# Narrow low-rank output products of a fused feed-forward block: issued for four tiles of f together instead of two

## The chip, the cores and the metric

The kernel runs on one core of one Trainium2 chip. The metric is the device time of one execution in microseconds (us); less is better. Three executions of the kernel before gave 2041.22, 2043.50 and 2044.27 us, median 2043.5 us. The profiled execution took 2042.64 us.

## The reference

The input `x` is 64 images of 128 x 512 (float32). Four residual blocks follow one another, each of the form `x = x + block(x)`:

1. a rigid warp of every image (rotation and shift, four-tap interpolation);
2. a feed-forward block with a shared low-rank correction and a low-rank correction by expert, one expert for each image;
3. an attention-like pooling over the 128 rows with one of three masks;
4. an adapter chosen by language, with a layer norm.

The change lies in block 2, with D = 512, F = 2048, rank 16 and 8 experts:

```python
hidden_i  = x @ wi.T + 2*(x @ common_wi_a.T) @ common_wi_b.T + 2*(x @ Wi_a[e].T) @ Wi_b[e].T
hidden_i  = relu(hidden_i)
hidden_o  = hidden_i @ wo.T + 2*(hidden_i @ common_wo_a.T) @ common_wo_b.T
hidden_o += 2 * (hidden_i @ Wo_a[e].T) @ Wo_b[e].T          # the low-rank output path
```

`hidden_i @ Wo_a[e].T` contracts F = 2048 down to 16 numbers for each row of the image. These are the narrow low-rank output products.

## The kernel before, in words

The engines run hand-written programs, ordered by semaphores alone; the order of the lines is the order of the queue of each engine. After a setup of some 130 us (weights transposed, common corrections folded into `wiT` and `woT`), a loop of bodies runs over pairs of images: there are NP = 32 pairs, and in body i TensorE (PE) does the feed-forward block of pair i, the pooling and adapter of pair i-1 (`steps`), and at its end the transposes of pair i+1. VectorE (DVE) meanwhile warps pair i+1, and so does GpSimd (POOL) with the gathers that the warp of the pair after it needs. ScalarE (ACT) evicts hidden tiles and does the exponentials and moments. Where 32-bit data would be needed, values are held as a high and a low half in float16, and a product takes three matmuls (`PARTS`).

Inside a body, PE goes through the 16 tiles f of 128 hidden columns. `up_main(f)` and `up_low(f)` (lines 1535 and 1542) make tile f; ACT evicts it and writes its high half (lines 1358 and 1360); DVE writes the low halves of two tiles at a time into `hidden_parts` (`hidden_low(g)`, line 995, tiles 2g and 2g+1) and counts `hidden_ready`. The ring `hidden_parts` holds 8 tiles (RING). `down(f)` comes LAG = 6 tiles later: six matmuls of 512 columns (line 1573), three for each of the two images, and, for every second f, the narrow products (line 1566) of tiles f and f+1. For each tile these are four matmuls of 128 columns with 32 weight columns: image k (two) by half hs (two), and each of the four writes a strip of its own, 32 rows of `low_ps`. So a group now is 8 narrow matmuls, two for each strip, and a body has 8 groups, at f = 0, 2, ..., 14.

The end of a body on PE is, in this order: `down(10)`, `down(11)`, the transposes `x1_T(0)` (line 1391, they wait for DVE's `add_warp(0)`, line 963), `adapter_out(1)` (lines 1520 and 1522, it waits for DVE's `adapted(0)`, line 1031), `down(12)`, `x1_T(1)` (it waits for `add_warp(1)`), `down(13)` to `down(15)`. The next body begins with `down_low` (line 1551), the narrow input products (line 1586, 24 matmuls with 32 weight columns, in two strips), `up_main(0)`, half of `up_main(1)`, and `up_low(0)`, which waits for DVE's `low_i_part` (line 977).

On DVE the matching stretch is: `adapted(0)` (line 1031), `hidden_low(7)` (line 995), the rest of the warp, `add_warp(1)` (line 963), `x1T_low(0)` (line 1001), some products, `adapted(1)`, `x1T_low(1)` (line 1001), `centre`, `low_o_part` (line 985), products, and in the next body `residual` (line 968) and `low_i_part` (line 977). `x1T_low(k)` waits for ACT's copy of what `x1_T(k)` wrote.

POOL's gather for a pair (line 607, then eight indirect DMAs at line 611) starts for the first image when DVE has read the window before (`win_used`); DVE's `products(0, 0, 4, w + 1)` near the end of the body (line 900) waits for its landing.

Of the kernel before, what the change touches and what calls it, by code (L numbers as in the profile page):

```python
# [11 lines left out]
FT = F // 128  # L12
# [51 lines left out]
def build(nc, x, fside, angle, tok_expert, tok_prompt, tok_lang, wi, wo, cwi_a, cwi_b, cwo_a, cwo_b,  # L64
# [4 lines left out]
    with ctx:  # L69
# [3 lines left out]
        def sem(name):  # L73
            return ctx.enter_context(nc.semaphore(name))
# [166 lines left out]
        hidden_ready = sem("hidden_ready")  # L241
# [39 lines left out]
        def ge(eng, s, n):  # L281

            if not isinstance(n, int) or n > 0:
                eng.wait_ge(s, n)
# [1100 lines left out]
        def _(pe):  # L1385
# [11 lines left out]
            def images(k):  # L1397

                return slice(k * T, (k + 1) * T)
# [3 lines left out]
            for n, (kind, j) in enumerate(jobs):  # L1403
# [33 lines left out]
                else:  # L1437
                    r, f = j
# [10 lines left out]
            def body(i, q):  # L1449
# [103 lines left out]

                def down(f):

                    pe.wait_ge(hidden_ready, i * (FT // 2) + (f // 2 + 1))
                    if f == 0:
                        ge(pe, x2_ready, i * 2)
                        pe.wait_ge(expert_oa_in, i * 32 + 32)
                    first = (f == 0)  # L1560
                    if f % 2 == 0:
                        for g in (f, f + 1):
                            for k, hs in itertools.product(range(2), range(2)):
                                at = (k * FT + g) * 2 * R
                                rows = slice(k * 64 + hs * 32, k * 64 + hs * 32 + 32)
                                low = t.matmul(low_ps[rows, images(k)], oa_now[:, at:at + 2 * R],  # L1566
                                               hidden_parts[:, hs, g % RING, k * T:(k + 1) * T],
                                               start=(g == 0), stop=(g == FT - 1))
                        if g == FT - 1:
                            low.then_inc(low_o_ps, 1)  # L1570
                    for k in range(2):
                        for n, (hs, ws) in enumerate(PARTS):
                            last = t.matmul(down_ps[k][:, :], hidden_parts[:, hs, f % RING, k * T:(k + 1) * T], woT[:, ws, f, :],  # L1573
                                            start=(first and n == 0), stop=False)
                    last.then_inc(down_done, 1)
# [18 lines left out]
                for f in range(2, FT):  # L1594
                    if ffn:
                        up_main(f)
                        up_low(f)
                        if f >= LAG:
                            down(f - LAG)
                    if tail:  # L1600
                        for step in steps.get(f, []):
                            step[0](*step[1:])
# [7 lines left out]
                if ffn:  # L1610
                    for f in range(FT - LAG, FT - LAG + 2):
                        down(f)
# [4 lines left out]
                if ffn:  # L1617
                    down(FT - LAG + 2)
# [32 lines left out]
```

## Time and profile before

| | |
|---|---|
| median of three executions | 2043.5 us |
| profiled execution | 2042.64 us |
| span of the profile, first to last instruction | 2041.0 us |
| PE busy | 1941.8 us (95%) |
| DVE busy | 1833.9 us (90%) |
| ACT busy | 1012.4 us (50%) |
| POOL busy | 1022.7 us (50%) |
| mean granted TensorE clock | 0.984 of full speed |
| narrow products, line 1566 | 2048 matmuls |

The span is what the profile covers; the execution's own time is 1.6 us more. A row of a timeline gives the start in us from the span's start, the time from the start of the first to the end of the last instruction of the row, the engine, the line, what is written from what, the shapes, and how many instructions were merged in it; in brackets the idle time just before it and what ended that. Matmuls overlap: the next one starts before the one before has ended, so prices are read from start to start.

### The profile page before, as it was taken

Reading aid. Unit: us, or ns where it says so; the run is one execution under the profiler, and the core shown is the slowest. Engines: PE = TensorE matmul, PEld = TensorE weight load, DVE = VectorE, ACT = ScalarE, POOL = GpSimd, SP = SyncE. Lnnn points to the kernel's source line nnn. Section 1 sums busy time; section 2 is a strip of 40 time slices with the busy share of each in tenths; the row PEclk is TensorE's granted clock in tenths of the full one; section 3 lists DMA queues with packets and bytes.
Section 4 is the critical chain, followed back from the end, with each engine's and each line's share of the span. In section 5 each row is a group of like instructions: output and inputs, shape, how many; then the busy total and the mean of one; then the engine's idle time right before and its main releaser. Section 6 shows DMA issues by size and latency. Waiting matters only on the chain.

```text
span 2041.0 us, 51990 instructions
## 1 busy us (share of the span) xinstructions
PE 1941.8 (95%) x15166; PEld 1303.3 (64%) x15166; DVE 1833.9 (90%) x6410; ACT 1012.4 (50%) x2676; POOL 1022.7 (50%) x1066
## 2 busy tenths in 40 slices
PE   4559999999999999999999999999999999999996
PEld 2336667666666676666666666666676666666763
DVE  8889999999999999999999999999999999999932
ACT  2434545555555455555545555555455555554533
POOL 5314474666454564544774645654544664765101
PEclk9779999999999999999999999999999999999998
DMA  9965565665567556655665665556656655663222
GB/s 219 253 190 141 129 144 142 155 159 148 137 155 165 147 142 160 153 144 136 162 149 154 141 168 140 139 145 171 147 145 151 159 149 135 152 163 120 77 81 72
DMA packets 340309, 302.98 MB, mean 148 GB/s; under 512 B 186562, under 2 KB 264460, under 8 KB 339642
## 3 DMA queue, kind: packets, MB, share of 16 engines
q1 hardware_dynamic: 294234, 184.03, 35.6%
q0 software_dynamic: 42624, 109.35, 21.9%
q10 hardware_dynamic: 3168, 6.29, 1.0%
q8 instruction: 121, 1.98, 0.4%
q14 instruction: 162, 1.33, 0.2%
HBM read 273.71 MB, written 65.70 MB: 166 GB/s over the span
## 4 chain that ended last, share of the span: by engine, by line
PE 65%; DVE 12%; DMA 6%; issue 6%; POOL 6%; ACT 3%; DVEq 2%; SPq 0%; POOLq 0%; ACTq 0%
PE bank L1573 25%; PE bank L1535 22%; POOL work L611 5%; DMA work<-strips,gather_now 4%; PE bank L1391 3%; DVE work L900 2%; PE bank L1467 2%; PE bank L1566 2%; DVE experts L900 2%; PE bank L1510 2%; PE bank L1520 2%; PE bank L1493 2%; PE bank L1542 2%; DVEq L879 1%; PE bank L1586 1%
## 5 line engine op out<-in xcount | busy, mean ns | idle before, releaser
L611 POOL DMA_INDIRECT work<-strips,gather_now x512 | 784.0, 1531 | 155.0 <-issue 135.2
L1535 PE MATMUL bank<-x1T,wiT 128*128 128x256 f16 x6144 | 757.3, 273 | 6.2 <-ACT hidden_parts L1360 6.2
L1573 PE MATMUL bank<-woT,hidden_parts 128*128 128x512 f16 x3072 | 738.7, 380 | 0.0
L1535 PEld LDWEIGHTS bank<-x1T,wiT 128*128 128x128 f16 x6144 | 598.1, 98 | 143.2 <-issue 45.8
L1573 PEld LDWEIGHTS bank<-woT,hidden_parts 128*128 128x128 f16 x3072 | 279.7, 98 | 287.9
L1358 ACT ACTIVATE hidden<-bank 128x256 f32<-128x256 f32 x512 | 196.4, 384 | 477.9 <-PE bank L1542 444.3
L900 DVE TENSOR_TENSOR work<-work 128x72 f32<-128x72 f32 x2112 | 387.3, 284 | 43.3 <-DMA work<-strips,gather_now 31.9
L900 DVE TENSOR_TENSOR experts<-work 128x72 f32<-128x72 f32 x1984 | 359.4, 283 | 0.5
L607 POOL TENSOR_TENSOR gather_now<-group_now,no_offset 128x8 int32<-128x8 int32 x64 | 28.5, 445 | 429.9 <-DVE experts L900 372.8
L995 DVE TENSOR_TENSOR hidden_parts<-hidden,hidden_parts 128x512 f16<-128x512 f32 x256 | 175.1, 684 | 22.0 <-ACT hidden_parts L1360 21.9
L1360 ACT ACTIVATE hidden_parts<-bank 128x256 f16<-128x256 f32 x512 | 193.9, 379 | 0.0
L627 POOL TENSOR_TENSOR newton<-rstd 128x2 f32<-128x2 f32 x96 | 26.6, 277 | 295.6 <-DVE rstd L1052 290.6
L917 DVE TENSOR_TENSOR work<-work 128x768 f32<-128x768 f32 x132 | 126.3, 957 | 23.3 <-DVE y L1038 19.8
L1542 PE MATMUL bank<-low_i,experts 128*128 128x256 f16 x512 | 140.1, 274 | 4.5 <-DVE low_i L977 4.5
L917 DVE TENSOR_TENSOR experts<-experts 128x768 f32<-128x768 f32 x124 | 118.2, 953 | 1.1
L1279 ACT ACTIVATE xT<-bank 128x512 f32<-128x512 f32 x128 | 76.9, 601 | 82.6 <-PE bank L1391 82.6
L640 POOL DMA_DIRECT2D x<-in_L_cond_beta_dram x64 | 61.7, 1054 | 102.9 <-DVE y L1031 102.5
L853 DVE TENSOR_TENSOR work<-group_now,frac_pix 128x256 f32<-128x256 f32 x256 | 96.2, 417 | 0.5 <-DMA offs<-offs_dram 0.3
L1374 ACT ACTIVATE x1T<-bank 128x512 f16<-128x512 f32 x64 | 38.0, 593 | 110.9 <-PE bank L1391 110.9
L1247 ACT ACTIVATE work<-work,one 128x512 f32<-128x512 f32 x128 | 91.3, 713 | 0.0
L1244 ACT ACTIVATE work<-work 128x512 f32<-128x512 f32 x128 | 80.3, 628 | 7.1 <-DVE work L853 6.4
L1566 PEld LDWEIGHTS bank<-hidden_parts,experts 128*32 128x32 f16 x2048 | 30.8, 94 | 80.8 <-issue 72.6
(207 smaller groups left out, 2449.5 us busy)
## 6 DMA issues: line engine op xcount, KB each, us to landing
strips<-in_x_dram SPq DMA_DIRECT2D x64, 532.0 KB
lw<-in_L_cond_W_dram SPq DMA_DIRECT2D x128, 256.0 KB, 4.8
xs<-in_x_dram SPq DMA_DIRECT2D x64, 256.0 KB, 3.0
experts<-ib_dram SPq DMA_DIRECT2D x64, 256.0 KB
gamma_b<-in_L_cond_gamma_dram SPq DMA_DIRECT2D x64, 256.0 KB, 5.5
x<-in_L_cond_beta_dram POOLq DMA_DIRECT2D x64, 256.0 KB, 5.4
out_dram<-y SPq DMA_DIRECT2D x64, 256.0 KB, 2.1
work<-strips,gather_now POOLq DMA_INDIRECT x512
```

What stands on the lines that cost most here:

```text
L611: g.indirect_dma_start(out=win[:, k, gi, :], out_offset=None, in_=first_half if isinstance(a, int) and a == 0 else flat, in_offset=bass.In ...
L853: v.tensor_tensor(tap_rows[:, ax, 0, m].rearrange("p (j g i) -> p j g i", g=NG, i=GP), fg.unsqueeze(1).unsqueeze(3).broadcast_to([128, GP ...
L900: last = v.tensor_tensor(into[:, :, :, j, :, row].rearrange("p a b g -> p g b a"), seen, wx.unsqueeze(2).broadcast_to([128, NG, TAPS, TAPS ...
L917: at_step[half] = signal(v.tensor_tensor(taps_of[:, 0], taps_of[:, 0], taps_of[:, b], ALU.add))
L995: v.tensor_tensor(hidden_parts[:, 1, f % RING:f % RING + 2, :], hidden[:, f % 4:f % 4 + 2, :], hidden_parts[:, 0, f % RING:f % RING + 2, : ...
L1244: s.activation(mid, before, ACT.Abs).then_inc(hat_mid, 1)
L1247: s.activation(mid, mid, ACT.Identity, scale=-1.0, bias=one[:, 0:1])
L1358: s.activation(hidden[:, f % 4, :], up_ps[f % 2][:, 0:2 * T], ACT.Relu, scale=1.0 / W_UP)
L1360: s.activation(hidden_parts[:, 0, f % RING, :], up_ps[f % 2][:, 0:2 * T], ACT.Relu, scale=1.0 / W_UP).then_inc(hidden_hi, 1)
L1535: t.matmul(b[:, 0:2 * T], wiT[:, ws, m, tile(f)], x1T[:, xs_, m, :], start=(m == 0 and ws + xs_ == 0), stop=False)
L1542: t.matmul(up_ps[f % 2][:, 0:2 * T], ewibT[:, tile(f)], low_i[:, :], start=False, stop=True).then_inc(up_done, 1)
L1573: last = t.matmul(down_ps[k][:, :], hidden_parts[:, hs, f % RING, k * T:(k + 1) * T], woT[:, ws, f, :], start=(first and n == 0), stop=False)
```

## The change

`down(f)` issues the narrow products at f = 0, 4, 8 and 12, for four tiles each time, instead of at every second f for two tiles. It waits on `hidden_ready` only there, and for two tiles more than it issued the wide matmuls for: at f it needs the low halves of tiles up to f+3. The count of matmuls is the same, and the wide matmuls of `down(f)` stay where they are. `low_o_ps`, which tells ACT that the narrow sums are complete, is now incremented in `down(12)`, where the narrow products of tile 15 are, instead of in `down(14)`.

```diff
                 def down(f):
 
-                    pe.wait_ge(hidden_ready, i * (FT // 2) + (f // 2 + 1))
+                    if f % 4 == 0:
+                        pe.wait_ge(hidden_ready, i * (FT // 2) + (f // 2 + 2))
                     if f == 0:
                         ge(pe, x2_ready, i * 2)
                         pe.wait_ge(expert_oa_in, i * 32 + 32)
                     first = (f == 0)
-                    if f % 2 == 0:
-                        for g in (f, f + 1):
+                    if f % 4 == 0:
+                        for g in range(f, f + 4):
                             for k, hs in itertools.product(range(2), range(2)):
                                 at = (k * FT + g) * 2 * R
                                 rows = slice(k * 64 + hs * 32, k * 64 + hs * 32 + 32)
```

## Rows read from the trace of the kernel before

**Rows 1.** The page: busy time of PE, and the chain that ended last, by engine.

```profile
PE 1941.8 (95%) x15166; PEld 1303.3 (64%) x15166; DVE 1833.9 (90%) x6410; ACT 1012.4 (50%) x2676; POOL 1022.7 (50%) x1066
...
PE 65%; DVE 12%; DMA 6%; issue 6%; POOL 6%; ACT 3%; DVEq 2%; SPq 0%; POOLq 0%; ACTq 0%
```

**Rows 2.** Timeline of PE in one body, up to the next body's first line 1542.

```profile
1541.76 0.27 PE L1542 MATMUL bank<-low_i,experts 128*128 128x256 f16 x1
...
1576.26 0.27 PE L1542 MATMUL bank<-low_i,experts 128*128 128x256 f16 x1
1576.37 1.46 PE L1573 MATMUL bank<-woT,hidden_parts 128*128 128x512 f16 x6
1577.66 1.05 PE L1510 MATMUL bank<-xT,lw 128*128 128x128 f32 x8
...
1579.87 0.27 PE L1542 MATMUL bank<-low_i,experts 128*128 128x256 f16 x1
1580.07 0.30 PE L1566 MATMUL bank<-hidden_parts,experts 128*32 128x128 f16 x8
1580.30 1.47 PE L1573 MATMUL bank<-woT,hidden_parts 128*128 128x512 f16 x6
1581.60 1.05 PE L1510 MATMUL bank<-xT,lw 128*128 128x128 f32 x8
...
1592.35 0.60 PE L1391 MATMUL bank<-ident,xs 128*128 128x128 f32 x4
...
1597.53 0.85 PE L1586 MATMUL bank<-x1T,experts 128*32 128x128 f16 x24
...
1600.29 0.27 PE L1542 MATMUL bank<-low_i,experts 128*128 128x256 f16 x1
```

**Rows 3.** The narrow products' lines over the span: count, duration min/median/max ns, starts.

```profile
L1566 PE MATMUL bank<-hidden_parts,experts x2048: 219/224/232, 151.0 to 2004.1; 128*32 128x128 f16 x187
...
L1586 PE MATMUL bank<-x1T,experts x768: 219/219/314, 131.1 to 1950.3; 128*32 128x128 f16 x192
```

**Rows 4.** Timeline of DVE at the end of the same body.

```profile
1586.40 0.68 DVE L995 TENSOR_TENSOR hidden_parts<-hidden,hidden_parts 128x512 f16<-128x512 f32 x1
...
1590.48 0.69 DVE L1001 SCALAR_TENSOR_TENSOR x1T<-bank,x1T 128x512 f16<-128x512 f32 x1 [0.89 <-ACT x1T L1374]
...
1593.62 0.69 DVE L1001 SCALAR_TENSOR_TENSOR x1T<-bank,x1T 128x512 f16<-128x512 f32 x1 [1.21 <-ACT x1T L1374]
...
1599.34 0.60 DVE L977 SCALAR_TENSOR_TENSOR low_i<-bank,low_i 32x128 f16<-32x128 f32 x2
```

**Rows 5.** DVE's waits over the span: us in total, times, longest us.

```profile
DVE x1T L1001 <- ACT x1T L1374: 41.9, 39, 1.9
DVE work L900 <- DMA work<-strips,gather_now: 31.9, 11, 3.1
```

**Rows 6.** Timeline of POOL: a gather of this body, and of the next.

```profile
1556.30 0.21 POOL L607 TENSOR_TENSOR gather_now<-group_now,no_offset 128x8 int32<-128x8 int32 x1 [5.38 <-DVE experts L900]
...
1558.71 1.24 POOL L611 DMA_INDIRECT work<-strips,gather_now  x1 [0.30 <-issue]
...
1614.82 0.20 POOL L607 TENSOR_TENSOR gather_now<-group_now,no_offset 128x8 int32<-128x8 int32 x1 [5.41 <-DVE experts L900]
...
1617.22 6.43 POOL L611 DMA_INDIRECT work<-strips,gather_now  x1 [0.30 <-issue]
...
1631.27 8.44 POOL L611 DMA_INDIRECT work<-strips,gather_now  x1 [0.31 <-issue]
```

**Rows 7.** The end of that next body: timeline of PE, and of DVE.

```profile
1649.34 0.29 PE L1566 MATMUL bank<-hidden_parts,experts 128*32 128x128 f16 x8
...
1659.18 0.28 PE L1542 MATMUL bank<-low_i,experts 128*128 128x256 f16 x1
...
1647.85 0.68 DVE L995 TENSOR_TENSOR hidden_parts<-hidden,hidden_parts 128x512 f16<-128x512 f32 x1
...
1658.52 0.60 DVE L977 SCALAR_TENSOR_TENSOR low_i<-bank,low_i 32x128 f16<-32x128 f32 x2
```

## Prediction, made before the kernel ran

> **What bounds the kernel now.** I read the page first. PE is busy for 95% of the span, and most of the chain that ended last runs through PE, but not all: DVE, POOL and a DMA hold stretches of it [rows 1]. So I looked at single bodies and asked which engine waits for which at their ends.
>
> An ordinary body is 58.53 us long, from one first `up_low` (line 1542) to the next [rows 2]. PE waits for almost nothing in it. DVE waits twice, 0.89 and 1.21 us, both times for ACT's copy of transposes that PE made late in the body [rows 4]. So DVE's own work is about 58.5 - 2.1 = 56.4 us, PE sets the pace, and what PE saves counts, up to some 2 us a body.
>
> In 11 bodies another wait shows on DVE: 31.9 us in total, 2.9 us each, for the landing of POOL's gather [rows 5]. There the second and the last indirect DMA of the gather hold POOL for 6.43 and 8.44 us, where the second took 1.24 us in the body before [rows 6]. This takes all of DVE's 2.1 us and more. That body was 1659.18 - 1600.29 = 58.89 us long on PE [rows 2, 7], and from one `low_i_part` to the next, on DVE, 1658.52 - 1599.34 = 59.18 us [rows 4, 7]. In such bodies DVE sets the end. As a check over the whole loop: 31 bodies lie between the first start of line 1586 and the last group of it, which starts about 0.6 us before the last start shown, so 1950.3 - 0.6 - 131.1 = 1818.6 us [rows 3]; 31 times 58.53 is 1814.4, and the rest, 4.2 us, is 0.38 us for each of the 11 late bodies.
>
> **What a group of narrow products costs now.** From `up_low` to wide matmuls without a group between them takes 1576.37 - 1576.26 = 0.11 us; with a group between, the narrow ones start 1580.07 - 1579.87 = 0.20 us after it, so 0.09 us goes on entering. From the first narrow matmul to the first wide one is 0.23 us. The six wide matmuls then take 1.30 us to the next start instead of 1.29, which is 0.01 more [rows 2]. Sum: 0.33 us a group, of which the streaming of data is the small part: the eight matmuls span 0.30 us and each lasts 0.224 us [rows 2, 3], so the last starts only 0.07 us after the first. The rest is getting into the narrow shape and out of it.
>
> **What a group of 16 costs.** The trace of before has no such group. Each strip gets four matmuls instead of two, so two more rounds. The nearest row is line 1586: 24 narrow matmuls, 12 in each of two strips, span 0.85 us with 0.219 us for one [rows 2, 3], so 11 steps take 0.63 us and a round 0.057 us. Two more rounds: 0.11 us, and a merged group costs 0.33 + 0.11 = 0.44 us. Bounds: if further rounds came as close together as the matmuls of one round, they would add nothing and a group would cost 0.33; if each further round waited until the one before had ended, it would add 0.224 us, and the group would cost 0.78. I take 0.44, because line 1586 has the same shape of matmul and keeps its pace over 12 rounds.
>
> One merge then saves 2 x 0.33 - 0.44 = 0.22 us. 2048 matmuls in groups of 8 are 256 groups, so there are 128 merges: 28.2 us of PE time, 0.88 us a body.
>
> **The edits that I cost at nothing.** (1) The wait for tiles f+2 and f+3. It bites nowhere if DVE's `hidden_low(f/2+1)` is done before PE gets there. The tightest place is `down(12)`, which now needs `hidden_low(7)`. In the ordinary body that ended at 1586.40 + 0.68 = 1587.1, ahead of even the transposes of the second image at 1592.35, and `down(12)` comes about 1.5 us before those [rows 2, 4]. In the late body it ended at 1648.53, and the narrow group of `down(12)` started at 1649.34: 0.81 us to spare [rows 7]. This does not shrink to nothing when PE gets faster, because `adapter_out(1)`, just ahead of `down(12)`, waits for `adapted(0)`, and `hidden_low(7)` is DVE's next instruction after it. Without that cover it would cost up to the 0.7 us by which PE arrives earlier, in late bodies alone, where DVE sets the end anyway. Behind the waiting instruction stand `x1_T(1)` and the last wide matmuls. (2) The waits that go away at odd f and at f = 2, 6, 10, 14: they were met long before. (3) `low_o_ps` comes one group earlier; ACT and DVE read it behind other work in their order, so it starts nothing earlier, and the queue of ACT has slack. (4) Weights of the narrow products, ring slots and DMAs: the same loads, and `hidden_parts` tiles are released by the wide matmuls as before.
>
> **Where part of the gain is lost.** First, in an ordinary body: `low_i_part` ends at 1599.94 and `up_low(0)` starts 0.35 us later [rows 2, 4]; in the late body the distance is 0.06 us [rows 7], which is the hand-over itself, so 0.29 us is spare. DVE's way there begins at its second wait for transposes, `x1_T(1)`. On PE's way from there to `up_low(0)` one whole group is removed (that of f = 14, 0.33 us), since its matmuls move in front of `x1_T(1)`. 0.33 - 0.29 = 0.04 us comes back as a wait of `up_low(0)`. An ordinary body gains 0.88 - 0.04 = 0.84 us.
>
> Second, the late bodies. DVE's 59.18 us does not depend on PE. Now the late body starts with 0.29 us of spare distance and uses it up, which is why PE shows 58.89. After the change there is no such reserve, so the body takes 59.18: nothing is gained and up to 0.29 us is lost.
>
> Sum, with 11 late bodies of 32: 21 x 0.84 - 11 x 0.29 = 17.6 - 3.2 = 14.4 us. The profiled execution took 2042.6 us, so 2028.2; it lies 0.9 us below the median. I forecast **2028 us**.
>
> **Rivals.**
>
> *The whole 28 us arrive* (2043.5 - 28.2 = 2015 us). This needs the late bodies to become rare. Against it: the second indirect DMA starts 2.41 us after the gather's first instruction when it is quick and 2.40 when it is slow [rows 6], so nothing that PE does sets which of them comes.
>
> *The gathers are late more often, and the kernel gets slower.* Each further late body costs 59.18 - 57.69 = 1.5 us, so 14.4 / 1.5, about 10 more (21 in all), end the gain; with all 30 bodies that have gathers it would be 2028 + 19 x 1.5 = 2056 us. For it: DVE waits less after the change, so POOL finds fewer gaps. The Trainium skill ("SBUF — State Buffer", section "SBUF: two separate sides") says that a DVE instruction in a two-port mode locks GpSimd out, so that descriptors of its DMAs cannot be written; by that, denser work on DVE would make more late gathers. Against it: both stalls lie in stretches where DVE runs without a gap already, and the waits that shrink (rows 4) come after them, at the end of the body.
>
> *No change to be seen* (2039.4 to 2047.6 us; 0.2% is about what a measurement of this kernel can tell). It takes 18 to 21 late bodies, or a merged group nearer 0.6 us, the gain half lost.
>
> *The rounds run one after the other.* At 0.78 us a merged group costs 0.12 us more than two groups now, 0.48 us a body, about 2043.5 + 21 x 0.48 = 2054 us; it decides above 0.66 us a group. The second round of today's groups starts within 0.07 us of the first, far inside its 0.224 us, and line 1586 repeats that eleven times [rows 2, 3]. The Trainium skill ("TensorE: Matmul & The Clock Gate", section "The mechanism") has weight loads overlap running matmuls only where the row group differs; all narrow ones here use all 128 rows, so by it the rounds would run one after the other, as in this rival. The trace disagrees for two rounds and, at line 1586, for twelve.
>
> **How the numbers follow.** My forecast with 4 to 18 late bodies: 0.73; that gives 2028 - 7 x 1.5 = 2017 to 2028 + 7 x 1.5 = 2038. The bounds of the group's price lie at either side of it: at 0.33 us an ordinary body gains 0.44 us more, 21 x 0.44 = 9 us, 2019. All 28 us: 0.06. No change: 0.11. Late gathers decide: 0.07. Serial rounds: 0.03. So faster 0.79, within 0.2% 0.11, slower 0.10. The range 2017 to 2038 leaves out the rivals and a tail.
>
> **What would show it.** Line 1566 in 128 groups of 16, about 0.41 us each, and the first wide matmul 0.34 us after the first narrow one. Ordinary bodies of 57.7 us and late ones of 59.1 to 59.2. DVE's wait before `x1T_low(0)` gone or nearly so and the one before `x1T_low(1)` still about 1.2 us; its wait for gathers still 2.9 us a time. A small wait of `up_low(0)` for `low_i_part` in nearly every body. No wait of line 1566 for line 995. The prediction fails if the count of late gathers changes much, or if 16 narrow matmuls take more than 0.5 us.

## The result, and the profile after

The changed kernel takes 2025.4 us (median of four executions, 2021.77 to 2026.99), the kernel before 2042.36 us beside it (2040.37 to 2044.27). The ratio is 0.9915, with a 95% interval of 0.9896 to 0.9933: 0.85% faster, 17 us. The forecast was 2028 us, 2017 to 2038. The profiled execution took 2026.99 us.

| | before | after |
|---|---|---|
| span of the profile | 2041.0 us | 2025.3 us |
| PE busy | 1941.8 us | 1922.4 us |
| narrow products | 256 groups of 8 | 128 groups of 16 |
| DVE's waits for gathers | 11 | 12 |

In the changed kernel the lines behind the diff are one higher: 1567 is the line of the narrow products, 1574 that of the wide ones, 1587 that of the narrow input products; 1535, 1542 and 1551 keep their numbers. From the page, the busy times and the chain that ended last by engine, as in [rows 1]:

```profile
PE 1922.4 (95%) x15166; PEld 1313.8 (65%) x15166; DVE 1830.5 (90%) x6410; ACT 1010.1 (50%) x2676; POOL 1040.3 (51%) x1066
...
PE 58%; DVE 16%; POOL 8%; issue 7%; DMA 7%; DVEq 2%; ACT 2%; SPq 0%; POOLq 0%; ACTq 0%
```

PE's part of the chain has gone from 65% to 58%, and DVE, POOL and the DMA have more of it. The timeline of PE in one ordinary body, from one first `up_low` to the next, answers to [rows 2]:

```profile
1299.48 0.28 PE L1542 MATMUL bank<-low_i,experts 128*128 128x256 f16 x1
...
1337.12 0.27 PE L1542 MATMUL bank<-low_i,experts 128*128 128x256 f16 x1
1337.32 0.41 PE L1567 MATMUL bank<-hidden_parts,experts 128*32 128x128 f16 x16
1337.66 1.47 PE L1574 MATMUL bank<-woT,hidden_parts 128*128 128x512 f16 x6
1338.97 1.05 PE L1510 MATMUL bank<-xT,lw 128*128 128x128 f32 x8
...
1342.36 4.05 PE L1574 MATMUL bank<-woT,hidden_parts 128*128 128x512 f16 x18
...
1355.12 2.14 PE L1535 MATMUL bank<-x1T,wiT 128*128 128x256 f16 x18
1357.13 0.28 PE L1542 MATMUL bank<-low_i,experts 128*128 128x256 f16 x1
...
1357.90 0.27 PE L1542 MATMUL bank<-low_i,experts 128*128 128x256 f16 x1
1358.36 1.48 PE L1535 MATMUL bank<-x1T,wiT 128*128 128x256 f16 x12 [0.19 <-ACT hidden_parts L1360]
```

Entering still takes 0.20 us instead of 0.11. A group of 16 spans 0.41 us, where 8 spanned 0.30, and the first wide matmul comes 0.34 us after the first narrow one, where it was 0.23: two more rounds cost 0.11 us, as forecast. Three blocks of six wide matmuls now run without a break (the row of x18). The body takes 1357.13 - 1299.48 = 57.65 us, 0.88 less than the 58.53 of [rows 2].

DVE at the end of that body, against [rows 4]:

```profile
1347.51 0.69 DVE L1001 SCALAR_TENSOR_TENSOR x1T<-bank,x1T 128x512 f16<-128x512 f32 x1 [0.23 <-ACT x1T L1374]
...
1350.77 0.69 DVE L1001 SCALAR_TENSOR_TENSOR x1T<-bank,x1T 128x512 f16<-128x512 f32 x1 [1.34 <-ACT x1T L1374]
...
1356.47 0.60 DVE L977 SCALAR_TENSOR_TENSOR low_i<-bank,low_i 32x128 f16<-32x128 f32 x2
```

The first wait has shrunk from 0.89 to 0.23 us, the second is 1.34 instead of 1.21. `low_i_part` ends at 1357.07 and `up_low(0)` starts at 1357.13: the 0.29 us to spare are used up, as forecast.

DVE's waits over the span, against [rows 5] (us in total, times, longest us):

```profile
DVE work L900 <- DMA work<-strips,gather_now: 34.7, 12, 3.6
DVE x1T L1001 <- ACT x1T L1374: 31.8, 34, 2.0
```

The gathers are late as before. One such body, on PE, with the body behind it, and then its wait on DVE:

```profile
1472.40 0.28 PE L1542 MATMUL bank<-low_i,experts 128*128 128x256 f16 x1
1473.18 0.27 PE L1542 MATMUL bank<-low_i,experts 128*128 128x256 f16 x1
1473.65 1.48 PE L1535 MATMUL bank<-x1T,wiT 128*128 128x256 f16 x12 [0.20 <-ACT hidden_parts L1360]
1474.97 0.27 PE L1542 MATMUL bank<-low_i,experts 128*128 128x256 f16 x1
...
1520.41 1.10 PE L1520 MATMUL bank<-lw,att 128*128 128x512 f32 x2 [0.64 <-DVE y L1031]
...
1531.52 0.28 PE L1542 MATMUL bank<-low_i,experts 128*128 128x256 f16 x1 [0.21 <-DVE low_i L977]
1532.30 0.27 PE L1542 MATMUL bank<-low_i,experts 128*128 128x256 f16 x1
1533.87 0.27 PE L1542 MATMUL bank<-low_i,experts 128*128 128x256 f16 x1
...
1588.96 0.28 PE L1542 MATMUL bank<-low_i,experts 128*128 128x256 f16 x1
```

```profile
1515.26 0.76 DVE L900 TENSOR_TENSOR work<-work 128x72 f32<-128x72 f32 x4 [3.07 <-DMA work<-strips,gather_now]
```

It takes 1531.52 - 1472.40 = 59.12 us, 0.23 more than the late body of [rows 7], and PE now shows waits for DVE at its end, for `adapted(0)` and for `low_i_part`. The body behind it takes 57.44 us, 0.21 less than an ordinary one. The rows show where: between the second and the third `up_low` there are 1.57 us instead of 1.79, because the wait of `up_main(2)` for ACT is gone.

### The profile page after: what moved, and what is told of

Same layout as the page of the kernel before. It is cut to its first block, busy times and chain, and to the rows that moved or that the text cites. A ratio compares the mean times of both kernels' runs of the same rounds, so it can differ in the third digit from the quotient of the medians.

```text
span 2025.3 us, 51990 instructions
## 1 busy us (share of the span) xinstructions
PE 1922.4 (95%) x15166; PEld 1313.8 (65%) x15166; DVE 1830.5 (90%) x6410; ACT 1010.1 (50%) x2676; POOL 1040.3 (51%) x1066
## 3 DMA queue, kind: packets, MB, share of 16 engines
q8 instruction: 121, 1.98, 0.4%
## 4 chain that ended last, share of the span: by engine, by line
PE 58%; DVE 16%; POOL 8%; issue 7%; DMA 7%; DVEq 2%; ACT 2%; SPq 0%; POOLq 0%; ACTq 0%
PE bank L1574 22%; PE bank L1535 20%; POOL work L611 7%; DMA work<-strips,gather_now 6%; DVE work L900 3%; PE bank L1391 3%; PE bank L1520 2%; DVE experts L900 2%; PE bank L1467 2%; PE bank L1510 2%; PE bank L1493 2%; PE bank L1542 2%; PE bank L1567 2%; DVEq L879 1%; DVE x L968 1%
## 5 line engine op out<-in xcount | busy, mean ns | idle before, releaser
L611 POOL DMA_INDIRECT work<-strips,gather_now x512 | 801.5, 1566 | 155.0 <-issue 136.1
L1574 PE MATMUL bank<-woT,hidden_parts 128*128 128x512 f16 x3072 | 728.2, 380 | 0.0
L1574 PEld LDWEIGHTS bank<-woT,hidden_parts 128*128 128x128 f16 x3072 | 290.3, 98 | 291.7 <-issue 1.2
L1244 ACT ACTIVATE work<-work 128x512 f32<-128x512 f32 x128 | 80.3, 627 | 5.2 <-DVE work L853 4.4
L1245 ACT ACTIVATE work<-work 128x512 f32<-128x512 f32 x128 | 79.5, 621 | 0.0
```

The source lines that it names most:

```text
L611: g.indirect_dma_start(out=win[:, k, gi, :], out_offset=None, in_=first_half if isinstance(a, int) and a == 0 else flat, in_offset=bass.In ...
L1244: s.activation(mid, before, ACT.Abs).then_inc(hat_mid, 1)
```

## Experiments

**The waits alone.** The kernel before with the waits of the changed one; the narrow products stay in groups of 8.

```diff
-                    pe.wait_ge(hidden_ready, i * (FT // 2) + (f // 2 + 1))
+                    if f % 4 == 0:
+                        pe.wait_ge(hidden_ready, i * (FT // 2) + (f // 2 + 2))
```

> Only the waits are changed: at f = 0, 4, 8, 12 for two tiles more, none at f = 2, 6, 10, 14; the narrow products stay in 256 groups of 8. If the gain of the change comes from entering and leaving the narrow shape half as often, nothing of it is here: ordinary bodies of 58.5 us, 2042 us, within 0.2% of the kernel before. Rival: the dropped waits pay a part; then 2025 to 2037 us.

Measured: 2041.44 us against 2041.08, ratio 1.000 (0.9991 to 1.001); ordinary bodies take 58.52 us. The waits neither cost nor give anything that can be seen. The whole gain comes from the grouping.

**Smaller groups.** The kernel before with the narrow products of each tile alone.

```diff
-                    if f % 2 == 0:
-                        for g in (f, f + 1):
+                    if True:
+                        for g in (f,):
```

> The narrow products of each tile alone, 16 groups of 4 a body, the other way from the change. If a group costs 0.27 us besides its further rounds (0.09 to enter, 0.17 from the first narrow to the first wide matmul, 0.01 after), a body pays 16 x 0.27 = 4.3 us instead of 8 x 0.33 = 2.7, so ordinary bodies take 60.2 us. That is more than the 59.2 us of DVE with a late gather, so late bodies take 60.2 us as well: 2042 + 32 x 1.65 - 4 = 2091 us. Rival: the price goes with the count of narrow matmuls, which is the same; then 2042 us.

Measured: 2119.4 us, ratio 1.0383 (1.0366 to 1.0401): the right way, but 28 us more than expected. The timeline of PE:

```profile
1576.21 0.27 PE L1542 MATMUL bank<-low_i,experts 128*128 128x256 f16 x1
1576.41 0.24 PE L1566 MATMUL bank<-hidden_parts,experts 128*32 128x128 f16 x4
1576.58 1.47 PE L1573 MATMUL bank<-woT,hidden_parts 128*128 128x512 f16 x6
1577.88 1.05 PE L1510 MATMUL bank<-xT,lw 128*128 128x128 f32 x8
...
1595.53 2.14 PE L1535 MATMUL bank<-x1T,wiT 128*128 128x256 f16 x18
1598.40 0.28 PE L1542 MATMUL bank<-low_i,experts 128*128 128x256 f16 x1 [0.73 <-DVE low_i L977]
```

The price of a group is as expected: 0.20 - 0.11 to enter, 0.17 from the first narrow to the first wide matmul, 0.01 after, 0.27 us. But a body takes 61.12 us, not 60.2, and at its end PE waits 0.73 us for DVE. From start to start, the way to `up_low(0)` over the 18 matmuls before it takes 2.87 us instead of the 1.98 of the kernel before, and these 0.89 us are nearly the whole difference. DVE in its turn waited for the narrow sums (timeline of DVE):

```profile
1593.41 0.60 DVE L985 SCALAR_TENSOR_TENSOR low_o<-bank,low_o 32x128 f16<-32x128 f32 x2 [1.72 <-ACT low_o L1336]
```

The last group, that of tile 15, now comes with `down(15)`, later than any group in the kernel before.

**Smaller groups, the last one not later.** The next run moves only tile 15's narrow products, to those of tile 14.

```diff
-                    if f % 2 == 0:
-                        for g in (f, f + 1):
+                    if f != FT - 1:
+                        for g in (f, f + 1) if f == FT - 2 else (f,):
```

> The narrow products of each tile alone, as in the run with groups of 4, but those of tile 15 together with tile 14's, so that the narrow sums are complete one tile earlier: 15 groups a body. That run took 61.1 us a body where 60.2 was expected; its trace shows DVE waiting 1.7 us a body for the narrow sums (line 985), and PE 0.73 us for DVE's low_i. If the late place of the last group is the reason, that wait is nearly gone, and a body costs 14 x 0.27 + 0.33 - 2.66 = 1.45 us more than before: 60.0 us, 2038 + 32 x 1.45 = 2085 us. Rival: small groups cost more than 0.27 us at another place; then 2110 us or more.

Measured: 2087.4 us, ratio 1.0223 (1.0206 to 1.0240), 2 us from what was expected. Bodies take 60.06 us, six of the seven with a late gather too (the seventh, whose gather was 4.2 us late, takes 60.57). PE's waits in the loop no longer hold one for `low_i_part`:

```profile
PE bank L1535 <- ACT hidden_parts L1360: 6.2, 28, 0.2
PE bank L1391 <- DVE xs L963: 0.2, 1, 0.2
```

So the place of the last group was the missing part. With groups of 4, 8 and 16 the price has now three points on one line, 0.27, 0.33 and 0.44 us: 0.22 us for the switching and 0.056 us for each round of four.

**The same 16 matmuls strip by strip.**

```diff
-                        for g in range(f, f + 4):
-                            for k, hs in itertools.product(range(2), range(2)):
+                        for k, hs in itertools.product(range(2), range(2)):
+                            for g in range(f, f + 4):
```

> The changed kernel with the 16 narrow matmuls of a group ordered strip by strip: four tiles of one strip in a row, then the next strip. If a merged group is cheap because the four strips run side by side, so that a round of four costs 0.06 us, this order makes it 16 steps of about 0.04 to 0.06 us: 0.7 to 0.9 us from the first narrow to the first wide matmul instead of 0.34, ordinary bodies of 59.1 to 59.8 us, 2060 to 2075 us. Rival: the hardware spreads them over the strips whatever the order, or the group's price is only that of switching; then about 2025 us.

Measured: 2025.5 us, ratio 0.9928 (0.9911 to 0.9944): the rival. The timeline of PE:

```profile
1306.44 0.44 PE L1567 MATMUL bank<-hidden_parts,experts 128*32 128x128 f16 x16
1306.81 1.47 PE L1574 MATMUL bank<-woT,hidden_parts 128*128 128x512 f16 x6
```

A group lasts 0.44 us instead of 0.41, and the first wide matmul starts 0.37 us after the first narrow one instead of 0.34; ordinary bodies take 57.77 us, 0.12 more for four groups. Sixteen matmuls of 0.219 us each, four in a row to one strip, are still through in hardly more than the time of four rounds: a strip does not wait until the strip named ahead of it in the program is finished. That the strips run side by side was right; that the program's order makes them do so was not.

**The wait for the gather moved back, in both kernels.** DVE's first products of the next pair, those that wait for the gather, move behind the last steps of the warp of the second image (`add_row(3, 2)`, `turn_warp(1)`, `add_warp(1)`); nothing else changes. The edit is the same in both:

```diff
                     if ahead:
                         offsets(0, 3, w + 1, q)
-                        products(0, 0, 4, w + 1)
                     add_column(3, 2)
-                    if ahead:
-                        products(0, 4, 8, w + 1)
                     weigh_rows(3)
-                    if ahead:
-                        products(0, 8, 10, w + 1)
                     next_fractions(3)
...
                     add_row(3, 2)
                     if ahead:
-                        products(0, 10, 12, w + 1)
+                        products(0, 0, 4, w + 1)
                     turn_warp(1)
                     if ahead:
-                        products(0, 12, 14, w + 1)
+                        products(0, 4, 8, w + 1)
                     add_warp(1)
+                    if ahead:
+                        products(0, 8, 14, w + 1)
                     x1T_low(0)
```

> The kernel before, with DVE's first products of the next pair (lines 900, the ones that wait for the gather) moved some 5 us later in DVE's order, behind the rest of the warp of the second image. If the 2.9 us by which a gather is late in 11 bodies is what lengthens these bodies, they take 58.5 us like the others: 2042 - 11 x 0.38 = 2038 us. Rival: late bodies are long for another reason; then 2042 us.

> The changed kernel with the same move of DVE's first products. If the late gathers are what withholds the rest of the 28 us, all bodies take about 57.65 us: 2038 - 28 = 2010 us. Rival: DVE has no room in the other bodies either, or the rest is lost at another place; then 2020 to 2026 us, about the changed kernel.

Measured: on the kernel before, 2038.8 us, ratio 0.9990 (0.9980 to 0.9999), and the bodies of the loop take 58.52 or 58.53 us, but for the second (58.78). On the changed kernel, 2010.05 us (2009.05 to 2011.04), ratio 0.9844 (0.9827 to 0.9860). From one to the other that is 28.7 us, the 28.2 of the forecast's gross sum. Slow gathers still come, as POOL's timeline shows:

```profile
1362.50 6.43 POOL L611 DMA_INDIRECT work<-strips,gather_now  x1 [0.30 <-issue]
...
1376.56 8.43 POOL L611 DMA_INDIRECT work<-strips,gather_now  x1 [0.30 <-issue]
```

Seven gathers of this run have such a last step of over 8 us, and ten in the run on the kernel before. But among DVE's waits the one for gathers is gone, but for one of 0.6 us in the first body; these are its first rows:

```profile
DVE x1T L1001 <- ACT x1T L1371: 32.4, 33, 2.0
DVE hidden_parts L995 <- ACT hidden_parts L1357: 28.9, 33, 5.6
```

From the third on, all bodies of the loop take 57.62 to 57.65 us, those with a slow gather too. That settles where the expected 28 us stayed: in the bodies whose end DVE set.

**Still larger groups.** With this move in place, three groups a body, for 6, 6 and 4 tiles, once with `down(0)` behind the `scores` step of its turn and once at its old place (the second diff left out).

```diff
-                    if f % 4 == 0:
-                        pe.wait_ge(hidden_ready, i * (FT // 2) + (f // 2 + 2))
+                    ends = {0: 6, 6: 12, 12: 16}
+                    if f in ends:
+                        pe.wait_ge(hidden_ready, i * (FT // 2) + ends[f] // 2)
...
-                    if f % 4 == 0:
-                        for g in range(f, f + 4):
+                    if f in ends:
+                        for g in range(f, ends[f]):
```

```diff
-                        if f >= LAG:
+                        if f > LAG:
                             down(f - LAG)
                     if tail:
                         for step in steps.get(f, []):
                             step[0](*step[1:])
+                    if ffn and f == LAG:
+                        down(0)
```

> The changed kernel with DVE's first products later (2010 us) and three groups a body, for 6, 6 and 4 tiles, at f = 0, 6 and 12; down(0) comes behind the scores step of the same loop turn, so that DVE's low halves of tiles 4 and 5 are there. By 0.22 us for each group that goes away, ordinary bodies take 57.42 us and the kernel 2003 us. Rival: DVE is the bound below 57.6 us, or the wait for tiles 4 and 5 takes the gain; then 2008 to 2011 us.

> The same three groups, but down(0) at its old place. The low halves of tiles 4 and 5 ended at 1025.0 us in one body of the kernel before, where the first narrow group started at 1024.84 us, so PE would wait 0.2 us here and lose what the group saves: 2009 us. Rival: the wait is shorter because PE is not ahead of DVE at this place; then 2003 to 2005 us.

Measured: 2005.1 us (2002.15 to 2008.87), ratio 0.9820 (0.9802 to 0.9837), and 2007.4 us, ratio 0.9833 (0.9817 to 0.9849). Ordinary bodies of the first take 57.42 us, 0.22 less than with four groups. A group of 24, in the timeline of the first run:

```profile
1315.59 0.52 PE L1565 MATMUL bank<-hidden_parts,experts 128*32 128x128 f16 x24
1316.04 1.47 PE L1572 MATMUL bank<-woT,hidden_parts 128*128 128x512 f16 x6
```

0.45 us to the first wide matmul, again 0.11 for two rounds. With `down(0)` in its old place PE waits for the low halves of tiles 4 and 5 less often than expected (waits of PE in the loop):

```profile
PE bank L1565 <- DVE hidden_parts L995: 0.7, 3, 0.3
```

Its bodies take 57.48 us, so most of the gain is kept. The two are not told apart by their times. By its median the first is the fastest version found; both beat both kernels.

## Why the prediction was right, and where it was not

- **The price of a group** (0.09 + 0.23 + 0.01 now, 0.44 merged, 0.22 saved a merge): shown. The rows of the changed kernel give 0.09, 0.34 and 0.01; ordinary bodies are 0.88 us shorter; groups of 4 and of 24 lie on the same line. The Trainium skill ("TensorEngine Tiling (Array Packing)", section "Key Properties") says that a change of tiling mode drains TensorE; the 0.22 us that every group pays, whatever its length, agrees.
- **Serial rounds**: refuted, for 16 and for 24 matmuls that all use the same rows; two more rounds cost 0.11 us each time, where 0.45 was this rival's price. The rule of the Trainium skill that the prediction names beside it ("TensorE: Matmul & The Clock Gate", section "The mechanism"), weight loads overlapping matmuls only where the row group differs, does not hold for these strips: their rounds start 0.056 us apart, while a matmul lasts 0.219 us.
- **The moved wait costs nothing**: shown for the loop, by the run with the waits alone and by the changed kernel, where line 1567 shows no wait for line 995 in any body but the first. The cover that I named, `adapter_out(1)` waiting for `adapted(0)`, does not exist in the first body, which has no pair before it. There the profiled execution had a twelfth late gather, and the new wait shows on PE's timeline:

```profile
184.40 0.41 PE L1567 MATMUL bank<-hidden_parts,experts 128*32 128x128 f16 x16 [4.16 <-DVE hidden_parts L995]
184.74 2.45 PE L1574 MATMUL bank<-woT,hidden_parts 128*128 128x512 f16 x6
186.98 1.06 PE L1391 MATMUL bank<-ident,xs 128*128 128x128 f32 x4
```

  I had written that line 1567 would wait nowhere for line 995. Behind these 4.16 us without a matmul the granted clock was 0.50 from 185.1 to 188.4 us, the lower of its two levels (1.2 GHz), and the six wide matmuls took 2.24 us to the next start instead of 1.31. Of the 3.4 us that the first body lost, 3.0 lie ahead of `x1_T(1)` and 0.4 behind it, where the clock was low. What the wait costs by itself was not measured: DVE's `add_warp(1)`, for which `x1_T(1)` waits next, ended only at 186.81. In the run with the other order of strips, whose first body has no late gather, the same wait is 0.48 us; PE then still waits 0.77 us for `add_warp(1)`, and that body takes 50.74 us, less than the 51.88 before.
- **`low_o_ps` earlier starts nothing earlier**: consistent with the changed kernel. The other direction does cost: one tile later made DVE wait 1.7 us a body. The slack that I called ACT's is one of DVE's, and it is less than one `down`.
- **The spare distance before `up_low(0)`**: used up as forecast, and the small wait is there, but it costs nothing; ordinary bodies gain 0.88 us, not 0.84. The kernel before has, ahead of the 1600.29 of [rows 2] and behind it:

```profile
1598.31 2.14 PE L1535 MATMUL bank<-x1T,wiT 128*128 128x256 f16 x18
...
1601.05 0.27 PE L1542 MATMUL bank<-low_i,experts 128*128 128x256 f16 x1
1601.55 0.72 PE L1535 MATMUL bank<-x1T,wiT 128*128 128x256 f16 x5 [0.23 <-ACT hidden_parts L1360]
```

  `up_low(0)` started 1.98 us after these 18 matmuls did; in the changed kernel it is 2.01 (1355.12 to 1357.13). But right behind it `up_main(2)` waits for ACT, and that wait is shorter by about as much: 0.46 us from the second `up_low` to it (1357.90 to 1358.36) instead of 0.50. ACT's timeline shows why:

```profile
1357.44 0.19 ACT L1305 ACTIVATION_READ_ACCUMULATOR beta_b<-y,neg_mean 128x1 f32 x1
1357.65 0.39 ACT L1358 ACTIVATE hidden<-bank 128x256 f32<-128x256 f32 x1
```

  It is busy with its moments (line 1305) until 1357.63 and only then evicts tile 0, which `up_low(0)` had finished by 1357.41. The step that failed is the price of that wait: I left out a second wait behind it, with some 0.2 us to spare.
- **The late bodies**: that they withhold the rest was right and is shown, since without their wait the full 28 us arrive. Their cost was mis-sized. I took 59.18 us from one body for all, and as not depending on PE. The 11 late bodies of the loop take 58.90 us in the mean (57.95 to 59.28), which is 1.26 more than an ordinary one and not 1.5, and six bodies behind them give 0.2 us back, out of the wait for ACT. So they lose nothing against the 58.92 of before, where I charged 0.29 us each. That is 3.2 us of the sum, more than the 2.6 us by which the result lies below 2028.
- **The sum** against the profiled spans: 19 ordinary bodies with 0.88 us are 16.7, the shorter bodies behind late ones make it 18.0 for the 30 bodies between; the first body lost 3.4 (its late gather), setup and end together gave 1.1; 15.7 us, the difference of the spans. The loss in the first body stands in no term of the forecast and went against the charges that did not come; that the total lies so near is partly luck.
- **The check over the whole loop** (4.2 us for 11 late bodies) came out by chance. It took the stretch from the first start of line 1586 for 31 ordinary bodies. From there to the first `up_low` pass 9.4 us instead of 2.8, and the first body takes 51.9 us instead of 58.5. The 0.38 us for a late body hardly misses all the same: the 11 take 58.92 us in the mean, 0.39 more than the others.
- **More late gathers, and a slower kernel**: did not come. How often a gather is slow is not settled: the profiles show 12 waits for it in the changed kernel, 7 with the other order of strips, 11 before, 4 in the run with the waits alone and 1 with groups of 4. What makes a gather slow was not tried.

## What to carry to other kernels

A short burst of matmuls in another array shape pays first for the way in and out (here 0.22 us a burst, against 0.056 us for each round of four): price it from start to start around the burst, and merge bursts until the data that they need are late. Then see which engine takes over when the first one gets faster, body by body; here a wait that had cost 0.4 us a body became worth 1.3. Moving that wait back in the other engine's order nearly doubled the gain, from 17 to 31 us, for no work removed.

## What the runs showed of the hardware that was not expected

The order of narrow matmuls to four strips hardly matters: four in a row to one strip cost 0.03 us a group more than going round the strips, where strips served one behind the other would have cost some 0.7 us (an estimate: 16 steps of 0.056 us in place of four).

POOL's gathers for the first image of a pair mostly take some 14.5 or some 24.9 us from line 607 on. The slow ones hold a step of 6.43 us and one of 8.43 us, a few only the first, in the changed kernels just the same. These lengths are DVE's: in the ten traces, 86 steps of the first kind all end 0.15 us before the end of the same transpose on DVE (line 954), and 74 of the second kind 0.2 us before the end of the same product (line 917), to within 0.02 us. In the run with tile 15's products moved, six of the second kind start 0.6 us earlier in DVE's order; they last 9.02 us and end at that same place. What starts such a step stays open.
